# Sparse attention: reciprocals of the sums read from PSUM, outputs at steps 7, 11, 15 and 3

## The chip, the core and the metric

One core of a Trainium2 chip runs the whole program in one launch. The metric is the device time of the kernel in microseconds (us). TensorE, VectorE, ScalarE, GpSimd and the DMA queues each work through their own list in order and meet at semaphores: an instruction may wait until a counter has reached a value, and adds to a counter when it is done.

## The reference

Two layers, each a cross-attention and an expert network, on x of shape (8, 256, 256), all float32. The second layer's attention is the sparse one, which the change touches:

```python
qg = qb[:, :, rows]
kg = kb[:, :, cols]
vg = vb[:, :, cols]
scores = jnp.einsum('bhpqd,bhpkd->bhpqk', qg, kg) * scale
attn = jax.nn.softmax(scores, axis=-1)
ob = jnp.einsum('bhpqk,bhpkd->bhpqd', attn, vg)
acc = jax.ops.segment_sum(ob.transpose(2, 0, 1, 3, 4), rows, num_segments=nb)
...
return out @ Wo.T
```

There are 16 heads of 16 columns and blocks of 64 rows. Each block pair (row block, column block) has a softmax of its own over its 64 keys; the results of a row block are summed. So there is one sum, and one reciprocal of it, for each query, head and key block.

## The kernel before

`attention` (L239) is built twice, with `sparse` true for the second layer. Each engine has one loop over the eight batch items (`steps`, L319), and in each step a loop n = 0 to 15 over the heads. The order inside a step is written out by hand, by constants that say at which n a thing is done (L308 to L312).

What a step i does on each engine, at slot n:

- TensorE: `scores_q` (called q0 to q15 in the prediction) makes item i+1's scores, for the maxima. How many of them come at each n is listed in `AHEAD` (L304): 2, 2, 1, 0, 2, 0, 2, 2, 3, 2 for n = 0 to 9. Two PSUM banks take turns, so q(k) waits for maximum k-2. `scores_k` (k0 to k15) makes item i's transposed scores, for the exponentials. Between these come the preparation of item i+2 (`turn_x` and `turn_c` at n = 0, `queries` at 1, `keys` at 4), `values` of item i+1 at 6, the transpose of the maxima (`max_turn`) at 11, the projection of item i-1 in two halves (`project_out`) at 12 and 13, and the `outputs` of a round.
- A round is four heads, so there are four rounds r to an item. `outputs` (L1100) makes 32 matmuls: 16 with the values, into PSUM bank 4, and 16 with ones, the sums, into bank 5. These two banks (`ps_o`) are the only ones that it has. Rounds 0, 1 and 2 come at n = 7, 10 and 15 (`OUTPUTS`), round 3 at n = 2 of the next step (`LAST_OUTPUTS`).
- ScalarE: the exponentials of the 16 heads (L738), eight buffers deep, the copies of the preparation, and `round_out` (L602): once a round is in PSUM it copies the sums to `sums[r % 2]` and the outputs to `out[r % 2]`, 128x512 each. The next round's matmuls wait for both copies.
- VectorE: the maxima of item i+1 (L823), as many at each n as `AHEAD` says, then `max_parts` at n = 12, then one quarter of a round's reciprocals, `invert` (L849), in place in `sums[r % 2]`, at every n: round 0 at n = 8 to 11, round 1 at 12 to 15, and rounds 2 and 3 at n = 0 to 7 of the next step. After n = 14 comes `residual` (L856) of item i-1, at the start of a step `norm_tokens` of item i+2.
- GpSimd: `weigh` (L481) multiplies the reciprocals by the counts of repeated blocks, the outputs by these, and adds the two halves into `oT`, which the projection reads. It also splits item i+2's queries and keys into parts.

Item i+2 is prepared in steps 0 to 5 only, and the maxima of item i+1 are made in steps 0 to 6; step 7 has neither. After the loops the last round, the last eight reciprocals, the last projection and the last residual follow.

Of the kernel before, what the change touches and what calls it, by code (L numbers as in the profile page):

```python
# [26 lines left out]
P = 128  # L27
# [11 lines left out]
ROUNDS = H // 4  # L39
# [199 lines left out]
def attention(nc, c, ins, layer):  # L239
    sparse = layer == 1  # L240
# [8 lines left out]
    with ExitStack() as st:  # L249
# [23 lines left out]
        if sparse:  # L273
# [7 lines left out]
            out, sums = ([sb(f"{n}{p}", [P, 512], F32) for p in range(2)] for n in ("out", "sums"))  # L281
        else:
            rec = sb("rec", [P, S], F32)
# [6 lines left out]
        s = sems(nc, f"a{layer}", names)  # L290
# [15 lines left out]


        TURN_X, TURN_C, QUERIES, KEYS, VALUES, MAXIMA = (0, 0, 1, 4, 6, 11) if sparse else (0, 0, 1, 4, 6, 10)  # L308
        OUTPUTS, LAST_OUTPUTS = ((7, 10, 15), 2) if sparse else ((7, 12, 15), 3)
        COUNT = 1  # L310
        REST, LOW = (4, 5), (4, 7)
        PROJECT = (12, 13) if sparse else (8, 8)  # L312
# [17 lines left out]
        def later(b, first=1):  # L330

            return not isinstance(b, int) or b >= first
# [131 lines left out]
        @block.gpsimd  # L464
        def _(pool):
            def split(b):

                rest(pool, b, 0, qf, s["q_hi"], s["q_rest"])
                rest(pool, b, 1, kf, s["k_hi"], s["k_rest"])
                low(pool, b, 0, qf, s["q_rest"], s["q_mid"], s["q_parts"])  # L470
                low(pool, b, 1, kf, s["k_rest"], s["k_mid"], s["k_parts"])

            def mask(i, n, p):

                if n == 0:
                    pool.wait_ge(s["counts"], i + 1)
                pool.wait_ge(s["exp"], H * i + n + 1)
                bits = pt[:, n % PB, :].bitcast(I32)
                nc.gpsimd.tensor_tensor(bits, bits, counts[p][:, :], ALU.mult).then_inc(s["p"], 1)  # L479

            def weigh(b, r, p):  # L481


                done = ROUNDS * b + r
                o, inverse = out[r % 2], sums[r % 2]
                pool.wait_ge(s["rec"], 4 * (done + 1))
                nc.gpsimd.tensor_tensor(inverse[:, REPEATED], inverse[:, REPEATED], times[:, REPEATED], ALU.mult).then_inc(s["o_step"], 1)  # L487
                pool.wait_ge(s["o_step"], 2 * done + 1)
                nc.gpsimd.tensor_tensor(o[:, :], o[:, :], inverse[:, :], ALU.mult).then_inc(s["o_step"], 1)
                pool.wait_ge(s["o_step"], 2 * done + 2)  # L490
                if later(b, 2) and r == 0:
                    pool.wait_ge(s["y_ps"], b - 1)
                nc.gpsimd.tensor_tensor(oT[p][:, r, :], o[:, 0:S], o[:, S:2 * S], ALU.add).then_inc(s["o"], 1)


            nc.gpsimd.memset(marks[SROWS:FALL, :], float(not sparse)).then_inc(s["mark"], 1)
            if not sparse:
                nc.gpsimd.memset(fall, -NEG).then_inc(s["mark"], 1)
            if sparse:
                rows = marks[SROWS:FALL, :].rearrange("r (n k) -> r n k", n=NBLK)  # L500
                for a in range(2):
                    pool.wait_ge(s["mark"], a + 1)
                    nc.gpsimd.affine_select(out=rows, in_=rows, compare_op=ALU.not_equal, fill=1.0, base=-a * NC,
                                            pattern=[[-1, NBLK], [0, BLOCK]], channel_multiplier=1).then_inc(s["mark"], 1)
            pool.wait_ge(s["mark"], 3 if sparse else 2)
            for p in range(2):
                nc.gpsimd.memset(vz[p][:, :, :, :], 0.0).then_inc(s["cst"], 1)
            if sparse:
                nc.gpsimd.memset(m[:, :, :], 0.0).then_inc(s["mzero"], 1)
            if not sparse:  # L510
                pool.wait_ge(s["q_parts"], 1)
                pool.wait_ge(s["keep"], 2)
                rest_tiles = NT - 2 * QT
                nc.gpsimd.tensor_tensor(c.keepdiag[:, 2 * QT:, :], c.ident[:, :].unsqueeze(1).broadcast_to([P, rest_tiles, P]),
                                        c.keep[:, 2 * QT:].unsqueeze(2).broadcast_to([P, rest_tiles, P]), ALU.mult).then_inc(s["keepdiag"], 1)
            if sparse:
                pool.wait_ge(s["q_parts"], 1)
                for t in range(2 * QT, NT, QT):
                    if t in first_tiles:
                        pool.wait_ge(s["back"][first_tiles.index(t)], 16)  # L520
                    nc.gpsimd.tensor_tensor(c.x[:, t:t + QT, :], c.x[:, t:t + QT, :], back[:, t:t + QT, :], ALU.add).then_inc(s["pairs"], 1)
            for i, p, has_max, has_prep in steps(pool):
                if sparse and later(i):
                    weigh(i - 1, 2, 1 - p)
                if sparse and has_prep:
                    split(i + 2)
                if sparse and later(i):
                    weigh(i - 1, 3, 1 - p)
                if sparse:
                    weigh(i, 0, p)  # L530
                    weigh(i, 1, p)
                else:
                    for n in range(H):
                        mask(i, n, p)
            if sparse:
                weigh(B - 1, 2, 1)
                weigh(B - 1, 3, 1)
            pool.wait_ge(s["q_parts"], B)
            pool.wait_ge(s["k_parts"], B)
# [3 lines left out]
        def _(act):  # L543
# [58 lines left out]
            def round_out(b, r):  # L602

                act.wait_ge(s["o_ps"], ROUNDS * b + r + 1)
                if later(b) or r >= 2:
                    act.wait_ge(s["o"], ROUNDS * b + r - 1)
                nc.scalar.copy(sums[r % 2][:, :], ps_o[:, 1, :]).then_inc(s["o_out"], 1)
                nc.scalar.copy(out[r % 2][:, :], ps_o[:, 0, :]).then_inc(s["o_out"], 1)  # L608

            def load_weights(i):  # L610
# [167 lines left out]
        def _(dve):  # L778
# [70 lines left out]
            def invert(b, r, k):  # L849

                if k == 0:
                    dve.wait_ge(s["o_out"], 2 * (ROUNDS * b + r + 1))
                quarter = sums[r % 2][:, k * P:(k + 1) * P]
                nc.vector.reciprocal(quarter, quarter).then_inc(s["rec"], 1)  # L854

            def residual(b):  # L856
                x = c.x[:, bass.ds(2 * b, 2), :]
# [108 lines left out]
            for i, p, has_max, has_prep in steps(dve):  # L966
                if has_prep:
                    norm_tokens(i + 2)
                if has_max:
                    dve.wait_ge(s["mT_ps"], i + 1)  # L970
                for n in range(H):
                    if has_max:
                        for k in AHEAD[n]:
                            maximum(i + 1, k)
                    if n == MAXIMA + 1 and has_max:
                        max_parts(i + 1)
                    if sparse:
                        if n >= 8:
                            invert(i, n // 4 - 2, n % 4)
                        elif later(i):  # L980
                            invert(i - 1, n // 4 + 2, n % 4)
                    elif n == 10 and not later(i):
                        take(3)
                    elif n == 13 and not later(i):
                        deviations(3)
                    elif n == 14 and not later(i):
                        split_bias()
                    elif n == LAST_OUTPUTS + 1 and later(i):
                        normalise(i - 1, OUTS - 1, 1 - p)
                    if n == QUERIES + 1 and has_prep and not sparse:  # L990
                        q_out(i + 2)
                    if n == REST[0] and has_prep and not sparse:
                        q_rest(i + 2)
                    if n == REST[1] and has_prep and not sparse:
                        k_rest(i + 2)
                    if n == LOW[0] and has_prep and not sparse:
                        q_low(i + 2)
                    if n == LOW[1] and has_prep and not sparse:
                        k_low(i + 2)
                    if n == VALUES + 1 and has_max and not sparse:  # L1000
                        v_out(i + 1, 1 - p)
                    if n == OUTPUTS[1] + 1 and not sparse:
                        normalise(i, 0, p)
                    if n == PROJECT[1] + 1 and later(i):
                        residual(i - 1)
# [9 lines left out]
        def _(pe):  # L1015
# [84 lines left out]
            def outputs(b, p, r):  # L1100
# [4 lines left out]
                    pe.wait_ge(s["v"], 2 * (b + 1))  # L1105
                tile, odd = divmod(r, 2)
                if sparse and (later(b) or r):
                    pe.wait_ge(s["o_out"], 2 * (ROUNDS * b + r))
                if not sparse and not odd and later(b):
                    pe.wait_ge(s["o"], OUTS * b + tile - 1)  # L1110
                for den in range(2):
# [910 lines left out]
```

## Time and profile before

| | |
|---|---|
| runs, us | 1010.05, 1000.0, 1009.58 (median 1009.58) |
| profiled execution, us | 1005.51 |
| its span, us | 1003.8 |
| mean granted clock of TensorE, share of full speed | 0.901 |
| sparse attention's loop, roughly | 545 to 772 us of the span |

A span is the time from the first to the last instruction in the trace; the rest of the profiled execution's time lies around it. A line of the trace's timeline gives the start, the time until the last of its instructions ended, the engine, the line of the kernel, the operation with its tiles and, in brackets, the idle time of the engine just before with what ended it. "x2" are two instructions in a row. The ends of matmuls are modelled, so distances on TensorE are taken from start to start. An instruction of VectorE or ScalarE may start before the one ahead of it has ended.

### The profile page before, as it was taken

The page shows a single profiled execution, that of the slowest core. Times are in us where ns is not written, and L with a number is a line of the kernel's source. Part 1 is how long each engine was busy: PE and PEld are TensorE (multiplying, and loading weights), DVE is VectorE, ACT ScalarE, POOL GpSimd, SP SyncE. Part 2 cuts the span into 40 slices and gives each one's busy share as a digit, 9 for nine tenths or more (in the row PEclk, how much of TensorE's full clock was granted, in tenths as well). Part 3 has the DMA queues.
Part 4 walks back from the last instruction along what each step waited for, and adds up shares of the span by engine and source line. Part 5 has one row for each costly group of instructions (what it writes and reads, how often), then busy time and mean ns, then how long its engine had stood idle before and what let it go on. Part 6 is the DMA issues. An engine that isn't in the chain of part 4 may idle for free. (4 is left out here: it accounts for less than half of the span.)

```text
span 1003.8 us, 19649 instructions
## 1 busy us (share of the span) xinstructions
PE 828.5 (83%) x6405; PEld 625.5 (62%) x6407; DVE 632.6 (63%) x1318; ACT 457.3 (46%) x749; POOL 424.6 (42%) x412
## 2 busy tenths in 40 slices
PE   5577999999976599999855999999885559999955
PEld 4463666556535589999732566666553549999942
DVE  5568777887634412222256699999986556656647
ACT  4653444434341344444231666666562235555522
POOL 2125666766790022222111355565454025555522
PEclk9887999999996589999955899999997669999987
DMA  6932544544313111011075555455411312222234
GB/s 174 146 98 79 126 109 113 127 133 113 81 44 125 50 37 39 31 42 27 27 138 148 130 130 146 136 140 132 118 46 39 100 27 72 71 69 73 69 123 160
DMA packets 127716, 95.12 MB, mean 95 GB/s; under 512 B 15994, under 2 KB 120607, under 8 KB 127520
## 3 DMA queue, kind: packets, MB, share of 16 engines
q1 hardware_dynamic: 103144, 57.88, 23.4%
q10 hardware_dynamic: 18936, 21.12, 7.1%
q0 software_dynamic: 5568, 15.25, 5.0%
q8 instruction: 38, 0.62, 0.3%
q14 instruction: 30, 0.25, 0.1%
HBM read 66.88 MB, written 26.50 MB: 93 GB/s over the span
## 5 line engine op out<-in xcount | busy, mean ns | idle before, releaser
L738 ACT ACTIVATE a_pt<-ps 128x512 f32<-128x512 f32 x256 | 145.0, 598 | 158.7 <-PE ps L1096 141.4
L479 POOL TENSOR_TENSOR a_pt<-a_pt,a_counts 128x512 int32<-128x512 int32 x128 | 163.9, 1307 | 109.1 <-ACT a_pt L738 108.4
L823 DVE TENSOR_REDUCE a_m<-ps 128x2 f32<-128x512 f32 (+1 forms) x256 | 164.4, 680 | 53.0 <-PE ps L1074 30.4
L1867 PE MATMUL ps<-f_xsT,f_w 128*128 128x128 f32 x1232 | 149.9, 279 | 0.0
L1071 PE MATMUL ps<-a_ks,a_qs 96*128 96x256 bf16 x512 | 113.4, 291 | 39.3 <-DVE a_m L823 23.2
L1867 PEld LDWEIGHTS ps<-f_xsT,f_w 128*128 128x128 f32 x1232 | 145.3, 195 | 0.1
L1897 PE MATMUL ps<-w,f_hT 128*128 x616 | 142.8, 380 | 2.2 <-DVE f_y L1696 1.3
L1897 PEld LDWEIGHTS ps<-w,f_hT 128*128 128x128 f32 x616 | 112.8, 191 | 15.6 <-issue 2.9
L1669 DVE TENSOR_TENSOR f_hT<-ps,f_b 128x512 f32<-128x512 f32 (+1 forms) x58 | 50.2, 866 | 110.5 <-PE ps L1867 108.6
L854 DVE RECIPROCAL a_sums<-a_sums 128x128 f32<-128x128 f32 x128 | 112.8, 918 | 4.7 <-ACT a_out L608 4.7
L1096 PE MATMUL ps<-a_qs,a_ks 99*128 99x256 bf16 (+1 forms) x512 | 95.2, 278 | 18.5 <-ACT a_pt L738 14.0
L1071 PEld LDWEIGHTS ps<-a_ks,a_qs 96*128 96x128 bf16 x512 | 46.5, 100 | 88.4 <-DVE a_m L823 51.0
L1448 POOL DMA_INDIRECT f_xs<-normed,f_source x58 | 59.3, 1022 | 98.2 <-DVE f_source L1662 75.8
L1512 ACT COPY f_w<-w 128x1024 f32 (+1 forms) x58 | 76.7, 1325 | 26.6 <-issue 16.3
L1523 ACT ACTIVATE f_hT<-f_hT 128x512 f32<-128x512 f32 (+1 forms) x58 | 44.7, 770 | 88.1 <-DVE f_hT L1669 88.1
L1096 PEld LDWEIGHTS ps<-a_qs,a_ks 99*128 99x128 bf16 (+1 forms) x512 | 44.6, 99 | 52.2 <-ACT a_pt L738 25.7
L1123 PE MATMUL ps<-a_pt,a_vz 128*32 128x256 f32 x1024 | 71.6, 399 | 5.3 <-POOL a_pt L479 4.1
L1123 PE MATMUL ps<-a_pt,den_ones 128*32 128x256 f32 x1024 | 70.6, 395 | 0.0
L1074 PE MATMUL ps<-floor,identb 128*128 128x256 bf16 (+1 forms) x256 | 65.3, 284 | 0.0
L1463 POOL DMA_INDIRECT results<-f_y,f_target x39 | 40.0, 1027 | 57.1 <-DVE f_y L1696 57.1
L1463 POOL DMA_INDIRECT results<-y_carried,f_target x19 | 18.7, 986 | 104.5 <-DVE y_carried L1698 104.5
L487 POOL TENSOR_TENSOR a_sums<-a_sums,a_times 128x256 f32<-128x256 f32 x32 | 23.3, 727 | 89.5 <-DVE a_sums L854 89.4
(285 smaller groups left out, 1234.3 us busy)
## 6 DMA issues: line engine op xcount, KB each, us to landing
w<-in_L_ffn_W ACTq DMA_DIRECT2D x32, 512.0 KB, 4.2
parts<-a_parts SPq DMA_DIRECT2D x32, 384.0 KB, 3.1
a_qs<-parts SPq DMA_DIRECT2D x192, 64.0 KB, 2.9
a_ks<-parts SPq DMA_DIRECT2D x168, 64.0 KB, 2.8
normed<-f_xn SPq DMA_DIRECT2D x8, 512.0 KB, 7.4
w<-results SPq DMA_DIRECT2D x10, 256.0 KB, 7.2
ctx<-in_ctx SPq DMA_DIRECT2D x8, 256.0 KB, 3.3
ctx_carried<-in_ctx SPq DMA_DIRECT2D x8, 256.0 KB, 4.9
```

Of the source, the lines that this page charges most:

```text
L479: nc.gpsimd.tensor_tensor(bits, bits, counts[p][:, :], ALU.mult).then_inc(s["p"], 1)
L738: nc.scalar.activation(pt[:, n % PB, :], ps_st[:, n % 2, :], ACT.Exp).then_inc(s["p" if sparse else "exp"], 1)
L823: nc.vector.tensor_reduce(dst, src, AX.X, ALU.max).then_inc(s["max"], 1)
L854: nc.vector.reciprocal(quarter, quarter).then_inc(s["rec"], 1)
L1071: op = nc.tensor.matmul(ps_s[:, n % 2, t * S:(t + 1) * S], qs[p][0:SROWS, head(n), t * P:(t + 1) * P], ks[p][0:SROWS, head(n), :], start=T ...
L1074: op = nc.tensor.matmul(ps_s[:, n % 2, t * S:(t + 1) * S], c.identb[:, :], c.floor[:, bass.ds(QT * b + t, 1), :].rearrange("p o k -> p (o ...
L1096: op = nc.tensor.matmul(ps_st[:, n % 2, t * S:(t + 1) * S], ks[p][0:KROWS, head(n), t * P:(t + 1) * P], qs[p][0:KROWS, head(n), :], start= ...
L1123: op = nc.tensor.matmul(out, lhs, rhs, start=start, stop=stop, tile_position=(0, 32 * g), skip_group_check=not sparse)
L1448: nc.gpsimd.indirect_dma_start(out=xs[q][:, :], out_offset=None, in_=xn_dram[:, :], in_offset=bass.IndirectOffsetOnAxis(ap=source[:, j:j + ...
L1512: nc.scalar.copy(w1[p][:, :], c.w1[:, bass.ds(e * (KT * F), KT * F)]).then_inc(s["w1"], 1)
L1867: op = nc.tensor.matmul(ps_h[p][:, f * P:(f + 1) * P], w1[p][:, k * F + f * P:k * F + (f + 1) * P], xsT[p][:, k, :], start=k == 0, stop=k ...
L1897: op = nc.tensor.matmul(ps_y, hT[p][:, f, :], c.w2[:, bass.ds(e * (FT * D) + f * D, D)], start=f == 0, stop=f == FT - 1)
```

## The change

ScalarE's copy of the sums is dropped. `invert` waits for the outputs of its round on TensorE instead of ScalarE's copies, reads the sums from PSUM and writes the reciprocals to `sums[r % 2]`; it also takes over the wait for GpSimd to have left that buffer. `outputs` waits for the four reciprocals of the round before, beside the one copy that is left. `weigh` gets a wait for that copy. The outputs of round 1 move from n = 10 to 11, those of round 3 from n = 2 to 3 of the next step, and the quarters of the reciprocals are spread 1, 1, 2, 0 over four slots instead of 1, 1, 1, 1.

```diff
-        OUTPUTS, LAST_OUTPUTS = ((7, 10, 15), 2) if sparse else ((7, 12, 15), 3)
+        OUTPUTS, LAST_OUTPUTS = ((7, 11, 15), 3) if sparse else ((7, 12, 15), 3)
...
                 pool.wait_ge(s["rec"], 4 * (done + 1))
+                pool.wait_ge(s["o_out"], done + 1)
...
-                nc.scalar.copy(sums[r % 2][:, :], ps_o[:, 1, :]).then_inc(s["o_out"], 1)
                 nc.scalar.copy(out[r % 2][:, :], ps_o[:, 0, :]).then_inc(s["o_out"], 1)
...
             def invert(b, r, k):
 
                 if k == 0:
-                    dve.wait_ge(s["o_out"], 2 * (ROUNDS * b + r + 1))
-                quarter = sums[r % 2][:, k * P:(k + 1) * P]
-                nc.vector.reciprocal(quarter, quarter).then_inc(s["rec"], 1)
+                    dve.wait_ge(s["o_ps"], ROUNDS * b + r + 1)
+                    if later(b) or r >= 2:
+                        dve.wait_ge(s["o"], ROUNDS * b + r - 1)
+                quarter = slice(k * P, (k + 1) * P)
+                nc.vector.reciprocal(sums[r % 2][:, quarter], ps_o[:, 1, quarter]).then_inc(s["rec"], 1)
...
                     if sparse:
-                        if n >= 8:
-                            invert(i, n // 4 - 2, n % 4)
-                        elif later(i):
-                            invert(i - 1, n // 4 + 2, n % 4)
+                        for k in ((0,), (1,), (2, 3), ())[n % 4]:
+                            if n >= 8:
+                                invert(i, n // 4 - 2, k)
+                            elif later(i):
+                                invert(i - 1, n // 4 + 2, k)
...
                 if sparse and (later(b) or r):
-                    pe.wait_ge(s["o_out"], 2 * (ROUNDS * b + r))
+                    pe.wait_ge(s["o_out"], ROUNDS * b + r)
+                    pe.wait_ge(s["rec"], 4 * (ROUNDS * b + r))
```

## Rows read from the trace of the kernel before

**Rows 1.** The page: the span.
```profile
span 1003.8 us, 19649 instructions
```

**Rows 2.** Windows: length, busy time (instructions) by engine, granted clock, DMA share, GB/s.
```profile
634.00:660.00 26.00, 24.57 (x233) 16.59 (x233) 24.84 (x38) 17.37 (x33) 14.17 (x16) 1.00 0.49 138
738.00:764.00 26.00, 19.39 (x216) 11.37 (x213) 20.76 (x27) 14.83 (x28) 15.62 (x17) 1.00 0.12 42
764.00:775.00 11.00, 3.21 (x8) 1.85 (x8) 4.34 (x25) 1.50 (x2) 4.89 (x10) 0.63 0.02 2
```

**Rows 3.** Timeline of TensorE over one step, 644 to 672 us.
```profile
644.40 1.07 PE L1123 MATMUL ps<-a_pt,a_vz 128*32 128x256 f32 x16
...
646.26 0.61 PE L1071 MATMUL ps<-a_ks,a_qs 96*128 96x256 bf16 x4
...
649.40 1.07 PE L1123 MATMUL ps<-a_pt,a_vz 128*32 128x256 f32 x16
...
651.72 0.38 PE L1096 MATMUL ps<-a_qs,a_ks 104*128 104x256 bf16 x2
...
656.14 1.07 PE L1123 MATMUL ps<-a_pt,a_vz 128*32 128x256 f32 x16
...
659.57 0.66 PE L1019 MATMUL ps<-ident,a_xn 128*128 128x128 f32 x4 [0.26 <-DVE a_xn L783]
...
663.36 0.39 PE L1071 MATMUL ps<-a_ks,a_qs 96*128 96x256 bf16 x2
...
663.89 1.07 PE L1123 MATMUL ps<-a_pt,a_vz 128*32 128x256 f32 x16
...
671.80 1.07 PE L1123 MATMUL ps<-a_pt,a_vz 128*32 128x256 f32 x16
```

**Rows 4.** Timeline of VectorE over the same step.
```profile
646.69 1.89 DVE L823 TENSOR_REDUCE a_m<-ps 128x8 f32<-128x512 f32 x3 [0.48 <-PE ps L1071]
648.50 0.94 DVE L854 RECIPROCAL a_sums<-a_sums 128x128 f32<-128x128 f32 x1
649.35 1.22 DVE L823 TENSOR_REDUCE a_m<-ps 128x8 f32<-128x512 f32 x2
650.49 2.57 DVE L854 RECIPROCAL a_sums<-a_sums 128x128 f32<-128x128 f32 x3
...
663.78 0.69 DVE L823 TENSOR_REDUCE a_m<-ps 128x8 f32<-128x512 f32 x1 [0.21 <-PE ps L1071]
664.39 1.75 DVE L854 RECIPROCAL a_sums<-a_sums 128x128 f32<-128x128 f32 x2
666.41 1.29 DVE L823 TENSOR_REDUCE a_m<-ps 128x8 f32<-128x512 f32 x2 [0.27 <-PE ps L1071]
667.62 1.75 DVE L854 RECIPROCAL a_sums<-a_sums 128x128 f32<-128x128 f32 x2
669.29 1.22 DVE L823 TENSOR_REDUCE a_m<-ps 128x8 f32<-128x512 f32 x2
```

**Rows 5.** Groups by line, 555 to 764: busy, mean ns, idle before and its releaser.
```profile
L854 DVE RECIPROCAL a_sums<-a_sums 128x128 f32<-128x128 f32 x127 | 112.0, 919 | 4.7 <-ACT a_out L608 4.7
...
L607 ACT COPY a_sums<-ps 128x512 f32<-128x512 f32 x32 | 18.7, 584 | 26.7 <-PE ps L1123 26.5
```

**Rows 6.** The dense layer's reciprocal from PSUM: shortest/median/longest ns, first and last start.
```profile
L843 DVE RECIPROCAL a_rec<-ps x16: 1748/1757/1759, 90.9 to 305.5; 128x256 f32<-128x256 f32 x16
```

**Rows 7.** Timeline of ScalarE: the copy of round 1's sums in that step.
```profile
651.40 0.58 ACT L607 COPY a_sums<-ps 128x512 f32<-128x512 f32 x1 [1.03 <-PE ps L1123]
```

**Rows 8.** Timeline of TensorE: round 2's outputs at the ends of steps 5 and 6.
```profile
710.88 1.07 PE L1123 MATMUL ps<-a_pt,a_vz 128*32 128x256 f32 x16
...
735.89 1.07 PE L1123 MATMUL ps<-a_pt,a_vz 128*32 128x256 f32 x16
```

**Rows 9.** Timeline of VectorE: a round in step 7, and the last two rounds.
```profile
747.98 3.39 DVE L854 RECIPROCAL a_sums<-a_sums 128x128 f32<-128x128 f32 x4 [1.65 <-ACT a_out L608]
...
758.46 6.63 DVE L854 RECIPROCAL a_sums<-a_sums 128x128 f32<-128x128 f32 x8 [1.11 <-ACT a_out L608]
```

## The prediction

> **What bounds the kernel now.** I read the windows first, then the groups by line, then the timelines of three engines over one step, because a step repeats. The profiled execution took 1005.51 us with a span of 1003.8 [rows 1]; the sums below are made against it, and the median of the runs shown, 1009.58, lies 4.1 above. The change touches only the sparse attention, about 545 to 772 us. There both TensorE and VectorE are nearly full: in 634 to 660 VectorE works 24.84 of 26 us, TensorE 24.57 and ScalarE 17.37 [rows 2]. So ScalarE has time to spare; the two others have 1.2 and 1.4 us in these 26.
>
> One step lasts 27.40 us: round 0's outputs start at 644.40 and the next step's at 671.80 [rows 3]. I call the output matmuls of round r "out r", the four reciprocals of that round "rec r". Between the four out starts lie 5.00 us (out 0 to out 1), 6.74 (1 to 2), 7.75 (2 to 3) and 7.91 (3 to 0) [rows 3]. The second thing to see in the timelines is an overlap: out 1 starts at 649.40, but the last of rec 0 ends only at 650.49 + 2.57 = 653.06 [rows 3, 4]. Likewise out 3 starts at 663.89, and the last of rec 2 ends at 664.39 + 1.75 = 666.14. TensorE may run ahead because ScalarE has taken both PSUM banks into SBUF and VectorE works on that copy.
>
> **What is removed.** 32 copies of the sums, 0.58 us each, 18.7 us of ScalarE [rows 5]. ScalarE isn't the bound, so that is worth nothing by itself. VectorE's reciprocals wait 4.7 us in all for ScalarE [rows 5], nearly all in the last step, which has no maxima to fill the time; this can come back.
>
> **What the reciprocals cost from PSUM.** The 128 remain on VectorE. From SBUF one takes 919 ns in the mean [rows 5]; in a row they start 0.82 apart (three last 2.57, two 1.75) and one by itself lasts 0.94 [rows 4]. The nearest row from PSUM is the dense layer's reciprocal, 1757 ns for 256 columns [rows 6]. Two pitches of 0.82 are 1.64, which leaves 0.12 of fixed cost, the same as 0.94 - 0.82 from SBUF. With a pitch of 0.81 the difference would be 0.01. I take 0, with bounds of -0.01 and +0.02 us each (the high one from the spread of the SBUF row's mean and single): at most 2.6 us over 128.
> The Trainium skill, "VectorE: DVE Perf Modes", section "The TRN2 errata", gives a VectorE operation 58 cycles of fixed cost from SBUF and 120 from PSUM, at 0.96 GHz. As an estimate from that page that is 65 ns more for each, 8.3 us over 128, so the sum would be about 6 us higher, as some three in four of them lie on the path. The dense row doesn't show such a difference.
>
> **The new wait.** TensorE's out r+1 now waits for all four rec r, since both work on the same PSUM bank. Behind it on TensorE are queued the next scores, so VectorE's maxima, and behind those the next reciprocals: each of the two engines then waits for the other. I follow one step from gate to gate, with the lengths of rows 3 and 4: an out occupies TensorE 1.86 us (644.40 to 646.26) and its result is with the next engine 2.00 after its start (649.40 to ScalarE's 651.40 [rows 7]); scores to maximum 0.43 (646.26 to 646.69); TensorE follows VectorE's last write by 0.06 to 0.1 (I take 0.06).
>
> Out 0 to out 1. Order on VectorE: three maxima, rec, two maxima, three recs; it is the same as before. From the start of out 0 the maxima begin at 2.29, and the last rec ends at 653.06 - 644.40 = 8.66. Out 1 starts at 8.72 where it started at 5.00: **+3.72**. Moving it from n = 10 to 11 puts k11 and the transpose of the maxima ahead of it; they fit in that wait. The moved rounds issue no DMA. ScalarE's copy of the numerators moves with them, and exp 12 behind it, which needs out 1 in any case; GpSimd's new wait for that copy costs nothing, as the copy ends some 2.6 after the start of an out and rec's last at 5.4 or later.
>
> Out 1 to out 2. TensorE now has only k12 to k15 and the two projections between: 656.14 - 651.72 = 4.42, with the out itself 6.28, where it took 6.74: **-0.46**. Rec 1 is ready after 2.00 + 3.39 + 0.06 = 5.45, so this wait is hidden by the projections. Without them out 2 would stand at this gate.
>
> Out 2 to out 3. The turn of x comes after two pairs of q and k0, six short matmuls 0.11 apart ((0.61 - 0.39) / 2 [rows 3]): 1.86 + 0.67 = 2.53. It no longer waits for VectorE's normalised tokens (0.26 now), as the reciprocal of 0.85 ahead of these has moved up. From the turn to q4 it is 3.79 (659.57 to 663.36), so q4 is at 6.32, its maximum at 6.75, and the two recs start 0.61 later (663.78 to 664.39) and last 1.75: 9.11, so out 3 at 9.17 instead of 7.75: **+1.42**. VectorE's own line (maxima, rec, maxima, rec) would be free at 6.27, so q4 decides.
>
> Out 3 to out 0. q5 can't start before out 3 is through: 1.86, maximum at 2.29, two maxima 1.21 (666.41 to 667.62), two recs 1.67 (to 669.29), two maxima 1.14 (649.35 to 650.49), two recs 1.75: 8.06, out 0 at 8.12 instead of 7.91: **+0.21**. TensorE's own work between takes no more than the 7.91 of before.
>
> A step grows by 3.72 - 0.46 + 1.42 + 0.21 = 4.89 us, to 32.3; five full steps give 24.5. The first step has no earlier round and only the first gate: 3.7. Step 6 has no preparation and is now faster, 735.89 - 710.88 = 25.01 [rows 8]. There VectorE alone sets out 2 to out 3: 2.29 + 1.14 + 0.85 + 1.14 + 0.85 + 0.61 + 1.75 + 0.06 = 8.69; then 8.12 + 8.72 + 6.28, in all 31.81: +6.8. In the last step nothing lies between: from out 2 at 735.89 to the end of the last reciprocal (758.46 + 6.63 = 765.09 [rows 8, 9]) it takes 29.20 now. Then it is 5.45 for each of four gates, 6.28 for the one with the projections and 5.39 for the last: 33.47, +4.3. Here the shorter way without the copies is already counted in. Together 3.7 + 24.5 + 6.8 + 4.3 = **39.3 us**, so 1005.5 + 39.3 = **1045** (1049 from the median of the runs).
>
> **The rivals.**
> *Only the first gate costs.* If queries and keys move up so far that out 3 and out 0 don't wait, 3.72 - 0.46 = 3.26 remains, over eight steps 26: **1031**. For it: the waits before the turn of x go. Against: q4 stands 3.79 behind the turn of x, and that turn can't come sooner than 2.53.
> *The wait is hidden, and the kernel is a little faster.* Place: the new wait of out 1 at n = 11. It decides if the last rec 0 ends before TensorE gets there; then only the 4.7 us of waits for ScalarE and at most 1.2 us of VectorE's idle time in each of six steps fall away: 12 at most, so **994 to 1001**. For it: out 1 and out 3 move back by one slot. Against: that slot holds some 0.45 us of matmuls, and the overlap is 3.66 us [rows 3, 4].
> *The clock falls too.* TensorE's work of some 25 us then fills only 78% of a step. In 764 to 775, with 3.21 us of work in 11, the granted clock was 0.63, so partly at 1.2 GHz [rows 2]. Against: in 738 to 764 TensorE worked 19.39 of 26, 75%, at 1.00. If one full step in eight runs at the lower level its 25 us double: **1070**.
>
> **How the numbers follow.** The forecast has 0.65, with a range of its own from 1037 to 1056: below, the full step at +4 (the queries not deciding), above, the PSUM bound of 2.6, the 4.1 to the median and a few waits of the loop's registers. Only the first gate: 0.12. The clock: 0.09. Hidden: 0.14, of which 0.05 over 1% faster and 0.09 within. 1%, some 10 us, is about what the measurement can tell from no change, since the runs of before differ by as much. So slower 0.86, same 0.09, faster 0.05. The range is 1026 to 1060: it holds the forecast and the second case, and leaves out the hidden one and most of the clock's.
>
> **What the profile will show.** If the steps are right: L1123 waits for VectorE's reciprocals at two places in a step, some 2 us each (ahead of out 1 and out 3) and about 0.4 ahead of out 0, not ahead of out 2; VectorE waits for L1071 at the maxima of q5 and q11, over 1 us each, and for L1123 ahead of rec 1; a step is 32 us; a reciprocal's mean stays within 0.02 us; the clock stays 1.00. The forecast is wrong if a step stays near 27.4, with rec 0 ended before TensorE needs it.

## The result and the profile after

The changed kernel takes 1064.68 us in the median of four runs (1059.29 to 1066.82), the one before 1009.82 beside it (1000.0 to 1011.57). The ratio is 1.057, interval [1.052, 1.062]: slower by 5.7%. The forecast had the sign and the waits that cause the loss; the time lies 4.7 us above the range's upper end of 1060, because outputs behind the waits ran slowly, which the forecast had left out.

The profiled execution took 1059.29 us, with these two lines on its page (span; and as in [rows 5], mean ns of one, then the idle time ahead and what ended it):

```profile
span 1057.6 us, 19699 instructions
...
L856 DVE RECIPROCAL a_sums<-ps 128x128 f32<-128x128 f32 x128 | 111.7, 919 | 34.0 <-PE ps L1127 34.0
```

A reciprocal takes 919 ns in the mean from PSUM, as it did from SBUF. VectorE now stands idle 34.0 us ahead of its reciprocals, where it was 4.7. The list of waits of the changed kernel from 545 to 830 us (total, times, longest) names the other two parties:

```profile
DVE a_m L823 <- PE ps L1074: 43.4, 22, 5.9
PE ps L1127 <- DVE a_sums L856: 36.8, 22, 3.6
DVE a_sums L856 <- PE ps L1127: 34.0, 13, 3.5
```

TensorE's outputs (L1127) wait for the reciprocals, VectorE's reciprocals for the outputs, and its maxima (L823) for the scores (L1074) that stand behind the outputs. The timeline of TensorE in the changed kernel over one step, as in [rows 3]:

```profile
640.73 1.07 PE L1127 MATMUL ps<-a_pt,a_vz 128*32 128x256 f32 x16
...
649.90 1.93 PE L1127 MATMUL ps<-a_pt,a_vz 128*32 128x256 f32 x16 [2.02 <-DVE a_sums L856]
651.61 1.84 PE L1127 MATMUL ps<-a_pt,den_ones 128*32 128x256 f32 x16
653.38 0.61 PE L1074 MATMUL ps<-a_ks,a_qs 96*128 96x256 bf16 x4
...
659.64 1.07 PE L1127 MATMUL ps<-a_pt,a_vz 128*32 128x256 f32 x16 [0.37 <-DVE a_sums L856]
...
668.37 1.93 PE L1127 MATMUL ps<-a_pt,a_vz 128*32 128x256 f32 x16 [2.05 <-DVE a_sums L856]
670.07 1.93 PE L1127 MATMUL ps<-a_pt,den_ones 128*32 128x256 f32 x16
671.94 0.61 PE L1099 MATMUL ps<-a_qs,a_ks 104*128 104x256 bf16 x2
...
677.23 1.07 PE L1127 MATMUL ps<-a_pt,a_vz 128*32 128x256 f32 x16
```

These are out 2, 3, 0, 1 and 2. The stalls are where the forecast put them: about 2.0 us ahead of out 3 and out 1, 0.37 ahead of out 0, none ahead of out 2. What it did not have is the length of the outputs behind the stalls: 649.90 to 653.38 is 3.48 us, 668.37 to 671.94 is 3.57, against 1.86 in [rows 3]. VectorE over the same step, as in [rows 4]:

```profile
648.09 1.76 DVE L856 RECIPROCAL a_sums<-ps 128x128 f32<-128x128 f32 x2
653.81 1.29 DVE L823 TENSOR_REDUCE a_m<-ps 128x8 f32<-128x512 f32 x2 [3.96 <-PE ps L1074]
...
661.94 1.89 DVE L823 TENSOR_REDUCE a_m<-ps 128x8 f32<-128x512 f32 x3 [1.21 <-PE ps L1074]
...
665.74 2.57 DVE L856 RECIPROCAL a_sums<-ps 128x128 f32<-128x128 f32 x3
...
672.08 3.39 DVE L856 RECIPROCAL a_sums<-ps 128x128 f32<-128x128 f32 x4 [3.04 <-PE ps L1127]
```

The last of rec 2 ends at 648.09 + 1.76 = 649.85 and out 3 starts at 649.90; the last of rec 0 ends at 668.31 and out 1 starts at 668.37. VectorE then waits for TensorE in its turn, 3.96 us for q5 and 3.04 for out 1: the two engines take turns where they used to overlap. The longer outputs make these waits longer too.

Whether the matmuls got slower or only look so is told by the windows (columns as in [rows 2]) of steps 1 to 5, first of the kernel before, then of the changed one:

```profile
582.00:711.00 129.00, 121.95 (x1150) 82.91 (x1146) 123.38 (x184) 87.65 (x163) 74.28 (x77) 1.00 0.52 138
```

```profile
582.00:746.50 164.50, 135.84 (x1144) 87.05 (x1143) 122.88 (x182) 77.06 (x140) 74.72 (x79) 0.92 0.37 108
```

With about as many matmuls TensorE is busy 135.84 us instead of 121.95, at a mean granted clock of 0.92 instead of 1.00. VectorE's work is the same, 122.88 and 123.38. The same columns over single outputs of the changed kernel, the two long ones above and one at full speed, show where the clock fell:

```profile
649.90:653.38 3.48, 3.48 (x32) 1.38 (x33) 0.00 (x0) 0.11 (x1) 3.29 (x4) 0.52 0.00 0
668.37:671.94 3.57, 3.57 (x32) 1.38 (x33) 0.63 (x2) 0.00 (x0) 2.72 (x3) 0.50 0.33 83
721.69:723.55 1.86, 1.86 (x32) 0.94 (x32) 0.00 (x0) 0.11 (x1) 1.76 (x2) 1.00 0.00 0
```

The slow outputs ran at a granted clock of 0.50 and 0.52, so nearly all the time at 1.2 GHz, the lower of the two levels; the other ran at 2.4.

The parts of the program ahead of and behind this loop vary by several us from run to run (the first output of step 0 starts between 555 and 565 us in the kernels below). So beside each run's time I give the loop's length in its trace: from the first out 0 to the last out 3 of the eight steps. It is 562.17 to 758.57, 196.4 us, in the kernel before, and 555.05 to 813.10, 258.1, in the changed one: +61.7. A loop's length comes from one trace of each kernel.

### The profile page after: what moved, and what is told of

Same layout as the page of the kernel before. It is cut to its first block and busy times, and to the rows that moved or that the text cites. A ratio compares the mean times of both kernels' runs of the same rounds, so it can differ in the third digit from the quotient of the medians.

```text
span 1057.6 us, 19699 instructions
## 1 busy us (share of the span) xinstructions
PE 842.5 (80%) x6406; PEld 627.9 (59%) x6407; DVE 633.5 (60%) x1318; ACT 443.0 (42%) x717; POOL 424.1 (40%) x412
## 5 line engine op out<-in xcount | busy, mean ns | idle before, releaser
L823 DVE TENSOR_REDUCE a_m<-ps 128x2 f32<-128x512 f32 (+1 forms) x256 | 164.3, 679 | 76.5 <-PE ps L1074 43.6
L1074 PE MATMUL ps<-a_ks,a_qs 96*128 96x256 bf16 x512 | 113.7, 292 | 42.1 <-DVE a_m L823 24.5
L856 DVE RECIPROCAL a_sums<-ps 128x128 f32<-128x128 f32 x128 | 111.7, 919 | 34.0 <-PE ps L1127 34.0
L1127 PE MATMUL ps<-a_pt,a_vz 128*32 128x256 f32 x1024 | 78.6, 430 | 43.0 <-DVE a_sums L856 36.8
L1074 PEld LDWEIGHTS ps<-a_ks,a_qs 96*128 96x128 bf16 x512 | 45.9, 101 | 94.8 <-DVE a_m L823 52.1
L1127 PE MATMUL ps<-a_pt,den_ones 128*32 128x256 f32 x1024 | 80.2, 436 | 0.0
L1127 PEld LDWEIGHTS ps<-a_pt,a_vz 128*32 128x32 f32 x1024 | 29.6, 116 | 71.5 <-issue 26.6
```

The costliest lines, as they stand in the source:

```text
L823: nc.vector.tensor_reduce(dst, src, AX.X, ALU.max).then_inc(s["max"], 1)
L856: nc.vector.reciprocal(sums[r % 2][:, quarter], ps_o[:, 1, quarter]).then_inc(s["rec"], 1)
L1074: op = nc.tensor.matmul(ps_s[:, n % 2, t * S:(t + 1) * S], qs[p][0:SROWS, head(n), t * P:(t + 1) * P], ks[p][0:SROWS, head(n), :], start=T ...
L1127: op = nc.tensor.matmul(out, lhs, rhs, start=start, stop=stop, tile_position=(0, 32 * g), skip_group_check=not sparse)
```

## The experiments

**The order alone.** The kernel before with the new places of the outputs and the new spread of the reciprocals; the copies and the old waits stay.

```diff
-        OUTPUTS, LAST_OUTPUTS = ((7, 10, 15), 2) if sparse ...
+        OUTPUTS, LAST_OUTPUTS = ((7, 11, 15), 3) if sparse ...
...
-                            invert(i, n // 4 - 2, n % 4)
+                        for k in ((0,), (1,), (2, 3), ())[n % 4]:
```

> The kernel before with the new order alone: outputs at 7, 11, 15 and 3, quarters 1, 1, 2, 0; ScalarE's copy of the sums and the old waits stay. Theory (the wait of TensorE for the reciprocals, and TensorE's clock behind it, make the whole difference): an output still needs no reciprocal, so a step stays near 27.4 us and the time within 1% of before, 1005 to 1015 us. Rival (the moved outputs delay the scores behind them and by these the maxima): a step of 28 to 29 us, 1015 to 1023 us.

1021.48 us, ratio 1.014 [1.007, 1.020]; loop 562.00 to 772.71, 210.7, +14.3. The theory's "within 1%" was missed. The time lies in the rival's range, but its cause isn't in the trace: from out 2 to the next out 0, where the moved out 3 lies, it takes no longer than before in steps 1 to 4 (15.58 us from 662.39 to 677.97; 15.66 before). The time is lost from out 0 to out 1. TensorE in that stretch of this kernel:

```profile
707.85 1.07 PE L1124 MATMUL ps<-a_pt,a_vz 128*32 128x256 f32 x16
...
713.40 0.39 PE L1097 MATMUL ps<-a_qs,a_ks 104*128 104x256 bf16 x2 [0.47 <-ACT a_pt L738]
714.09 0.44 PE L1083 MATMUL ps<-ident,a_m 128*128 128x128 f32 x2 [0.30 <-DVE a_m L823]
714.46 1.91 PE L1124 MATMUL ps<-a_pt,a_vz 128*32 128x256 f32 x16
716.12 1.95 PE L1124 MATMUL ps<-a_pt,den_ones 128*32 128x256 f32 x16
718.00 0.39 PE L1097 MATMUL ps<-a_qs,a_ks 104*128 104x256 bf16 x2
```

Out 1 used to fill the time in which TensorE had to wait for an exponential (for k11) and for VectorE's last maximum (for the transpose, L1083). Moved behind both, it leaves those waits open, starts 6.6 to 6.9 us after out 0 in steps 0 to 6 instead of 5.0, and runs slowly in five of the eight steps, 3.54 us here. In the changed kernel this lies inside the longer wait for rec 0.

**The transpose behind the outputs.** The same with one more exchange, to test that reading.

```diff
+                    if n in OUTPUTS:
+                        outputs(i, p, OUTPUTS.index(n))
                     if n == MAXIMA and has_max:
                         max_turn(i + 1)
-                    if n in OUTPUTS:
-                        outputs(i, p, OUTPUTS.index(n))
```

> The new order alone, as in the first run of it, but at n = 11 the outputs of round 1 are issued ahead of the transpose of the maxima instead of behind it. Theory: the order alone cost 1.4% because the transpose waits for VectorE's last maximum, and the outputs stood behind that wait (6.6 to 6.9 us after round 0's outputs instead of 5.0, and slow in five of eight steps); ahead of it they start after about 5.2 us and the time is back to 1003 to 1012 us. Rival (round 3 at n = 3 costs, since the scores of n = 4 come later): 1014 us or more.

1016.26 us, ratio 1.011 [1.007, 1.016]; loop 560.35 to 762.01, 201.7, +5.3. By the loops the reading is right for 9 of the 14.3 us; in the times the intervals of the two runs overlap. The expected time is missed. The measured one lies in the rival's range, but out 3's move doesn't cost here either: out 2 to out 0 takes 15.64 us (656.17 to 671.81).

```profile
643.74 1.07 PE L1124 MATMUL ps<-a_pt,a_vz 128*32 128x256 f32 x16
...
649.28 0.39 PE L1097 MATMUL ps<-a_qs,a_ks 104*128 104x256 bf16 x2 [0.47 <-ACT a_pt L738]
649.60 1.07 PE L1124 MATMUL ps<-a_pt,a_vz 128*32 128x256 f32 x16
...
651.47 0.44 PE L1083 MATMUL ps<-ident,a_m 128*128 128x128 f32 x2
```

Out 1 is now 5.86 after out 0, not 5.2, for k11 ahead of it still waits 0.47 for an exponential; but the outputs run at full speed in all steps but one, and the transpose waits for nothing.

**The wait alone.** The order alone, plus TensorE's wait for the reciprocals. ScalarE still copies the sums and VectorE still works in SBUF.

```diff
                     pe.wait_ge(s["o_out"], 2 * (ROUNDS * b + r))
+                    pe.wait_ge(s["rec"], 4 * (ROUNDS * b + r))
```

> As the order alone, plus TensorE's wait for the four reciprocals of the round before; the sums are still copied and the reciprocals still work in SBUF, so the wait has no purpose here but to cost. Theory: the whole loss is back, with the gates of the changed kernel (8.7 us from the start of round 0's outputs to round 1's) and slow matmuls behind the stalls; a little more than the changed kernel, as the copies delay the first reciprocal by 1.1 us where nothing covers it (step 7): 1060 to 1075 us. Rival (reading PSUM from VectorE, or both engines at one bank, slows the outputs): 1045 us or less, outputs of 1.9 us throughout.

1085.8 us, ratio 1.079 [1.074, 1.084]; loop 558.08 to 830.06, 272.0. That is 61.3 more than with the order alone, from one wait that no data need. Out 0 to out 1 takes 8.71 to 8.81 in steps 0 to 6, as in the changed kernel, and TensorE behind the stall:

```profile
640.13 1.93 PE L1125 MATMUL ps<-a_pt,a_vz 128*32 128x256 f32 x16 [1.97 <-DVE a_sums L854]
641.83 1.93 PE L1125 MATMUL ps<-a_pt,den_ones 128*32 128x256 f32 x16
643.70 0.61 PE L1097 MATMUL ps<-a_qs,a_ks 104*128 104x256 bf16 x2
```

VectorE never reads that bank here, and the outputs still take 3.57 us. So neither the reading from PSUM nor two engines at one bank makes them slow. It is also 14 us longer in the loop than the changed kernel, more than I expected, and VectorE's idle time ahead of its reciprocals is 51.7 us in this trace against 34.0. Out 0 to out 1 takes no longer with the copy, as VectorE has maxima to do ahead of those reciprocals. Of the 14 us, 11.8 are in steps 0, 6 and 7, which lack some of the other work: from out 2 of step 6 to out 3 it is 6.63 us instead of 5.54, with the copy on the path, and more of the outputs there are slow. So what the change removes is worth something, but only beside the wait that it adds.

**The stalls filled.** The changed kernel with a projection of the queries once more ahead of out 1 and out 3, in steps 0 to 5; nobody reads its result.

```diff
                     if n == LAST_OUTPUTS and later(i):
+                        if sparse and has_prep:
+                            for again in range(1):
+                                project(M1, wq, xT)
                         outputs(i - 1, 1 - p, ROUNDS - 1)
...
+                    if n == 11 and sparse and has_prep:
+                        pe.wait_ge(s["qf"], prepared)
+                        for again in range(1):
+                            project(M0, wq, xT)
                     if n in OUTPUTS:
```

> The changed kernel with one more projection of the queries (four matmuls in the code, eight in the trace, 1.7 us) in front of the outputs of round 1 (into M0) and of round 3 (into M1), in steps 0 to 5, where TensorE stalls for 2.0 us; the results are overwritten before anyone reads them. Theory (the matmuls after a stall run at the lower clock because TensorE stood idle): the outputs behind the filled stalls take 1.9 us again instead of 3.5, some 9 to 11 of them, so 15 to 18 us less than the changed kernel, 1043 to 1052 us, with the gates as predicted. Rival (the outputs are slow for another cause than the idle time, such as the reciprocals that VectorE has just read from that bank): as slow as the changed kernel, 1059 to 1067 us.

1050.89 us, ratio 1.043 [1.038, 1.048]; loop 562.68 to 808.05, 245.4, so 12.7 less than the changed kernel with more work on TensorE; 15 to 18 were expected. One step of its timeline, with the two fillers (L1045) at 700.82 and 716.25, and its windows for steps 1 to 5:

```profile
694.23 1.07 PE L1127 MATMUL ps<-a_pt,a_vz 128*32 128x256 f32 x16 [0.37 <-DVE a_sums L856]
...
700.82 1.89 PE L1045 MATMUL ps<-a_xT,wT 128*128 128x256 f32 x8
702.95 1.07 PE L1127 MATMUL ps<-a_pt,a_vz 128*32 128x256 f32 x16 [0.25 <-DVE a_sums L856]
...
709.26 1.07 PE L1127 MATMUL ps<-a_pt,a_vz 128*32 128x256 f32 x16
...
716.25 1.89 PE L1045 MATMUL ps<-a_xT,wT 128*128 128x256 f32 x8
718.43 1.07 PE L1127 MATMUL ps<-a_pt,a_vz 128*32 128x256 f32 x16 [0.29 <-DVE a_sums L856]
...
726.56 1.07 PE L1127 MATMUL ps<-a_pt,a_vz 128*32 128x256 f32 x16 [0.37 <-DVE a_sums L856]
```

```profile
587.50:741.50 154.00, 140.92 (x1216) 97.23 (x1216) 122.74 (x182) 77.03 (x140) 74.93 (x78) 0.99 0.39 115
```

The clock is 0.99, and all eleven outputs behind a filled stall take 1.86 or 1.87. At these eleven places eight outputs took 2.7 to 3.6 us in the changed kernel; the five others that were so long there, at places without a filler, are so here too. TensorE still waits for VectorE ahead of most of them, but for 0.25 to 0.41 us. So the slow outputs come from TensorE's idle time. One filler, at 635.01 in step 2, ran slowly itself, 3.2 us instead of 1.7, so there out 1 came 10.02 us after out 0; ahead of it TensorE had only waits of 0.2 to 0.6 us. The Trainium skill, "Perfetto Trace Analysis", section "Matmul Optimizations", says that TensorE scales its power with use and that matmuls should run back to back. The trace agrees: the mean clock is 0.99 with the stalls filled and 0.92 without.

**The old order with the change.** Outputs at 7, 10, 15 and 2, quarters 1, 1, 1, 1, all else as changed.

> The changed kernel with the old order: outputs at 7, 10, 15 and 2, quarters 1, 1, 1, 1. Theory: the order softens the change. The last reciprocal of round 3 then comes behind two more maxima (1.1 us later ahead of the next step's round 0), those of round 1 behind the residual, and the short matmuls of n = 11 don't fit in the wait (0.45): 2 to 4 us a step more than the changed kernel, 1075 to 1095 us. Rival (the order doesn't matter or was the cause of the loss): 1066 us or less.

1108.74 us, ratio 1.100 [1.093, 1.106]; loop 562.06 to 861.28, 299.2. The order is no cause of the loss beside the wait: without it the change costs 44 us more (1108.74 - 1064.68; 41.1 in the loop), more even than the 10 to 30 that the theory expected. In the list of waits TensorE's waits for reciprocals rise from 36.8 us at 22 places to

```profile
PE ps L1126 <- DVE a_sums L856: 77.0, 31, 3.7
```

**Half of the rounds.** In one kernel only rounds 1 and 3 are read from PSUM, in the other only rounds 0 and 2; the others go through the copy again, and the outputs after these wait for ScalarE's copies and not for the reciprocals. Both have the new order.

```diff
+                if r in COPIED:
+                    nc.scalar.copy(sums[r % 2][:, :], ps_o[:, 1, :]).then_inc(s["s_out"], 1)
...
+                    if (r - 1) % ROUNDS in DIRECT:
+                        pe.wait_ge(s["rec"], 4 * (ROUNDS * b + r))
+                    else:
+                        pe.wait_ge(s["s_out"], 2 * b + (COPIED.index(r - 1) + 1 if r else 0))
```

> The changed kernel, but rounds 0 and 2 go through ScalarE's copy of the sums again and the outputs after them wait for that copy; only rounds 1 and 3 are read from PSUM. Theory: the two stalls of 2 us ahead of the outputs of rounds 1 and 3 go, as these follow the copied rounds; what is left is the order's own loss (1021 us with the order alone) and 0.2 to 0.4 us a step ahead of round 0, while the wait ahead of round 2 is hidden by the projections (5.45 against 6.28 us): 1015 to 1030 us. Rival (each direct round costs alike): half of the loss, about 1043 us.

> The other half: rounds 0 and 2 are read from PSUM, rounds 1 and 3 copied. Theory: both stalls are there, with slow matmuls behind most of them, so nearly the whole loss of the changed kernel: 1052 to 1068 us, 8.7 us from the start of round 0's outputs to round 1's. Rival (each direct round costs alike): about 1043 us.

Rounds 1 and 3: 1025.33 us, ratio 1.020 [1.015, 1.025]; loop 564.60 to 777.42, 212.8, only 2.1 more than the order alone. Rounds 0 and 2: 1063.87 us, ratio 1.059 [1.055, 1.064]; loop 560.73 to 809.65, 248.9, 38 more than the order alone, of the 47 that the whole change adds to it. TensorE's waits for reciprocals, first with the odd rounds and then with the even ones:

```profile
PE ps L1140 <- DVE a_sums L866: 6.4, 8, 2.2
```

```profile
PE ps L1140 <- DVE a_sums L866: 31.8, 15, 3.6
```

So it isn't the direct reading that costs but the round at which it is done: it is nearly free where something else is to be done before the next outputs, as the projections behind round 1.

**Less work for VectorE.** Two runs that looked for a version faster than both. In the first the normalisation of the tokens moves from VectorE to GpSimd, GpSimd's work on round 1 moves to the next step, and a round's first reciprocal waits for the first copy only; in the second SyncE also issues the context's load ahead of the rows of the maxima.

```diff
+                nc.gpsimd.tensor_tensor(xn[:, :, :], c.x[:, pair, :], ... , ALU.subtract) ...
+                nc.gpsimd.tensor_tensor(xn[:, :, :], xn[:, :, :], ... , ALU.mult) ...
...
-                    dve.wait_ge(s["o_out"], 2 * (ROUNDS * b + r + 1))
+                    dve.wait_ge(s["o_out"], 2 * (ROUNDS * b + r) + 1)
...
+                if sparse and later(i):
+                    max_rows(i, p)
...
-                if has_max:
+                if has_max and not sparse:
                     max_rows(i + 1, 1 - p)
```

The last two edits are those of the second run.

> The kernel before with less on VectorE: the normalisation of item i+2's tokens, 0.97 us a step, moves to GpSimd as two operations, ahead of its work on round 1 (which moves to the next step with it), and the first reciprocal of a round waits for ScalarE's first copy only. Theory (in the kernel before, too, VectorE's line sets the step): 0.5 to 1 us a step less in steps 0 to 5 and up to 2 us in step 7, so 998 to 1004 us with 1005 to 1008 before. Rival (TensorE sets the step): within 2 us of before.

> The run with the normalisation on GpSimd again, and on SyncE's queue the load of the next context goes ahead of the two transfers of the maxima's rows instead of behind them. Theory: what VectorE gave up there came back as waits of 0.85 us for that context and 0.52 us for those rows at the start of each step; the first goes, so 0.5 to 1 us a step in steps 1 to 5, 1000 to 1005 us and a loop 3 to 5 us shorter than before's 196.4 (first output to last). Rival (the rows of the maxima, TensorE or ScalarE set the start of a step anyway): a loop within 1.5 us of 196.

1010.8 us, ratio 1.004 [1.001, 1.008], loop 561.56 to 758.08, 196.5; and 1009.06, ratio 1.003 [0.999, 1.007], loop 556.65 to 752.82, 196.2. In the loop both rivals were right: nothing is gained; the first run's time lies 4 us above the one before beside it, outside its rival's 2 us. In the first run TensorE no longer waits for the normalised tokens at the start of a step (2.3 us from 582 to 711 in the kernel before), but in three of the steps it waits for two transfers instead:

```profile
658.47 0.39 PE L1110 MATMUL ps<-a_qs,a_ks 104*128 104x256 bf16 x2 [0.52 <-DMA a_qs<-a_mp]
...
660.16 0.65 PE L1033 MATMUL ps<-ident,ctx_carried 128*128 128x128 f32 x4 [0.85 <-DMA ctx_carried<-in_ctx]
```

In the second the wait for the context is gone from the list of waits, and TensorE's wait for the maxima's rows is larger, 3.2 us from 582 to 711 where it was 1.3. This fits a kernel before in which VectorE isn't the only bound: TensorE, 121.95 of 129 us, and the start of a step stand right behind it. As each run moves several things at once, it is a reading and not shown. No kernel here beats the one before.

## Why the prediction was right and where it was wrong

The gates, step by step. Distances of the starts of the outputs in us; the changed kernel in the step from 640.73 to 677.23, the filled one from 694.23 to 726.56:

| | before | forecast | changed | stalls filled |
|---|---|---|---|---|
| out 0 to out 1 | 5.00 | 8.72 | 8.73 | 8.72 |
| out 1 to out 2 | 6.74 | 6.28 | 8.86 | 6.31 |
| out 2 to out 3 | 7.75 | 9.17 | 9.17 | 9.17 |
| out 3 to out 0 | 7.91 | 8.12 | 9.74 | 8.13 |
| step | 27.40 | 32.29 | 36.50 | 32.33 |

- Removed copies worth nothing by themselves, reciprocals at the same price from PSUM: right, 919 and 919 ns. The estimate from the Trainium skill, "VectorE: DVE Perf Modes", section "The TRN2 errata", 65 ns more for each, does not show in this operation; the measurement decides.
- The four gates: right to 0.03 us in the step of the last column, where TensorE runs at full speed, and to 0.1 from step 1 to out 2 of step 5 of that kernel, but for the gap with the slow filler. Step 6 was forecast at 8.69 from out 2 to out 3 and took 8.88; a gate in step 7 at 5.45 and took 5.52 to 5.54.
- "An out occupies TensorE 1.86 us": here the prediction failed. I carried the length from [rows 3] past stalls that TensorE did not have there. 13 of the 32 outputs in the changed kernel took 2.7 to 3.6 us, 44.1 together; at 1.87 each they would have taken 24.3, so this is 19.8 us. In the table they are the two gaps with an excess, 8.86 and 9.74. The trace of the kernel before had one such output already, out 2 of step 0, behind waits of 0.93 and 0.20 us for exponentials; its window (columns as in [rows 2]) has a clock of 0.52:

```profile
572.20:575.75 3.55, 3.55 (x33) 1.48 (x33) 3.55 (x6) 0.71 (x2) 2.26 (x4) 0.52 0.77 125
```

- The sum: the forecast was 39.3 us to the end of the last reciprocal, 40.4 to the last out 3, as the final 1.13 of gain lies behind it. The loop grew by 61.7. Of the 19.8, 18.5 lie in the loop as measured, as the last out 3 is slow too but ends behind it. With these, less 1.7 for the slow out of the kernel before, the forecast comes to 57.2. Of the 4.5 us that are left, 2.4 are work behind a slow output that was still slow: a projection with the scores ahead of it in two steps (2.4 instead of 1.7 us at 672.34 and 778.13), 0.9 each, and 0.6 behind the out 3 at 686.40. Another 0.5 is out 2 of step 0: no projection hides rec 1 there, and the forecast counted no gate for it. The cause of the rest is open.
- "The clock stays 1.00", and the clock's rival at 0.09: wrong in size and shape, though its 1070 us is nearer to the measured 1064.68 than the forecast is. I looked for one full step at the lower level and took the 75% at full clock in 738 to 764 [rows 2] as the argument against it. In that stretch of the kernel before, the timeline shows TensorE idle for 1.15 to 1.29 us at a time; here the two long gaps of a step are 2 us. The mean share of work was a poor guide; the length of a single gap doesn't settle it either, as the last section shows.
- The other two rivals, only the first gate and the wait hidden: neither came. That the moved outputs' slot would cost nothing was right inside the change, where the gate covers it, and would have been wrong alone: +14.3 us in the loop.

## What to carry to other kernels

A copy out of PSUM, on an engine with time to spare, can be what lets two busy engines overlap: before it is dropped, look whether the last reader will be done before the producer comes back to that bank. Here it was 3.7 us late, and one line of each timeline showed it. The Trainium skill, "Perfetto Trace Analysis", section "Optimizing Tensor Performance", asks for matmul groups to rotate through PSUM banks so that emptying one overlaps the next. Here there is a single pair, and with a reader that has other work the loop grew from 196.4 to 258.1 us; a second pair was not tried.

A stall of a busy TensorE has a price of its own beside its length: work out the time also with the matmuls behind it at 1.2 GHz. Where such a stall can't be avoided, matmuls without a use in it can pay: 12.7 us of the loop here.

## What the runs showed of the hardware

- Behind a stall of 2.0 us the next 32 matmuls of 128x256 took mostly 3.3 to 3.6 us instead of 1.87, in a stretch with a mean clock of 0.92; with eight matmuls in the stall, 1.86 or 1.87 and 0.99. Two of these long outputs had a granted clock of 0.52 and 0.50.
- The stall alone does not decide it. In the changed kernel out 3 stood behind 2.02 us in steps 2 and 5 too, and took 1.86; with only the even rounds from PSUM this was so in steps 2 to 5 for out 3, while out 1 behind 2.0 us was slow in each. Nor is a long stall needed: with the order alone five of the eight out 1 were slow, the one at 714.46 at a clock of 0.52, behind waits of 0.47 and 0.30 us. In the changed kernel's step from 640.73, TensorE has four shorter waits, 0.20 to 0.57 us, between out 0 and the stall ahead of out 1, and none between out 2 and the one ahead of out 3. That doesn't say why out 3 is slow in some steps; what tells these apart was not tried.
